# The causal attention of a four-stage transformer kernel, written out in 64 head steps with work of later heads interleaved

### Which function is being tuned?

```
q = jnp.einsum('bsh,he->bse', x, w_q).reshape(b, sq, GROUPS, HPG, KVC)
kv = jnp.einsum('bsh,he->bse', x, w_kv)
k, v = jnp.split(kv, 2, axis=-1)
scores = jnp.einsum('bqgpd,bkgd->bgqpk', q, k) * (SCALE / LAYER_INDEX)
scores = jnp.where(causal[None, None, :, None, :], scores, -jnp.inf)
probs = jax.nn.softmax(scores, axis=-1).astype(x.dtype)
ctx = jnp.einsum('bgqpk,bkgd->bqgpd', probs, v).reshape(b, sq, HEADS * KVC)
return jnp.einsum('bse,eh->bsh', ctx, w_dense)
```

### What was edited?

The first attention gets a function of its own. The steps of all four chunks are one written-out sequence without loops. Scores are made two heads ahead and queries three (before one and two). Keys of one group and values of one tile of 128 tokens are made within the steps of the chunk before they are needed in (six matmuls every fourth step each), not all at the head of a chunk. All query weights are split once and kept; output weights are still loaded and split in every step. The normalisation moves from VectorE to GpSimd, probabilities have three buffers, and values are read in place, without a copy of ScalarE in each step. The exponentials of a head run in two halves, one in each of two steps. The output projection of the head before stays between the transposes and the context, and the queries now stand behind the transposes too. The transposed probabilities and the context's two parts go from two buffers to one.

```diff
-def attention(nc, k, tag, a, mix):
+def causal_attention(nc, k, tag, a):
...
+        three = lambda name, shape, dt=F32: [one(f"{name}{i}", shape, dt) for i in range(3)]
+        xc_high, xc_low = two("xc_high", [P, KT, CH], F32R), two("xc_low", [P, KT, CH], F32R)
...
+        wq_high, wq_low = one("wq_high", [P, HEADS, HID], F32R), one("wq_low", [P, HEADS, HID], F32R)
...
+        probs = three("probs", [P, 2, WIDE])
...
+        y, qk_bank, ov_bank = [k.bank[0], k.bank[1]], k.bank[2], k.bank[7]
...
+        def program(prologue, step, epilogue):
+            prologue()
+            for g in range(ALL):
+                step(g, g // HEADS, g % 4)
+            epilogue()
+        quad_made_in = lambda g: g // 4 + 1
+        tile_made_in = lambda g, c: 4 * (c + 1) + g % HEADS // 4
+        makes_keys = lambda g, b: b == 0 and quad_made_in(g) < QUADS
+        makes_values = lambda c, b: b == 1 and c + 1 < NCH
...
+                def normalise(g):
+                    b = g % 3
+                    pool.wait_ge(inverted, g + 1)
+                    for i in range(2):
+                        rows = probs[b][:, :, AT[i]:AT[i] + SEEN[i]]
+                        last = nc.gpsimd.tensor_tensor(rows, rows, inverse[b][:, i].unsqueeze(2).to_broadcast([P, 2, SEEN[i]]),
+                                                       ALU.mult)
+                    last.then_inc(normed, 1)
...
+                def step(g, c, b):
+                    if g >= 1:
+                        out_weights_low(g - 1)
+                    if g + 1 < ALL:
+                        normalise(g + 1)
+                    if g in (0, 4):
+                        query_weights_low(2 + g // 4)
...
+                def prologue():
+                    keys(0)
+                    values(0, 0)
+                    queries(0)
+                    values(1, 0)
+                    queries(1)
+                    values(2, 0)
+                    scores(0)
+                    queries(2)
+                    values(3, 0)
+                    scores(1)
+                def step(g, c, b):
+                    if g + 2 < ALL:
+                        scores(g + 2)
+                    turn_probs(g)
+                    if makes_values(c, b):
+                        values(tile_made_in(g, c), g)
+                    if g + 3 < ALL:
+                        queries(g + 3)
+                    if g >= 1:
+                        project_out(g - 1)
+                    tiles = 4 * NCH if c + 1 == NCH else tile_made_in(g, c) + (1 if b >= 1 else 0)
+                    context(g, c, tiles)
+                    if makes_keys(g, b):
+                        keys(quad_made_in(g))
+                program(prologue, step, lambda: project_out(ALL - 1))
...
+                def exponentials(g, i):
+                    b = g % 3
+                    act.wait_ge(peaked, g + 1)
+                    for s in range(2):
+                        row = probs[b][:, s, AT[i]:AT[i] + SEEN[i]]
+                        last = nc.scalar.activation(row, row, ACT.Exp, bias=minus_peak[b][:, i, s:s + 1],
+                                                    accum_out=total[b][:, i, s:s + 1])
+                    if i == 1:
+                        last.then_inc(exped, 1)
...
+                def step(g, c, b):
+                    if g >= 1:
+                        take_context(g - 1)
+                        if makes_keys(g - 1, (g - 1) % 4):
+                            take_keys(quad_made_in(g - 1))
+                        out_weights_high(g - 1)
+                    if g + 1 < ALL:
+                        exponentials(g + 1, 1)
+                    if g % HEADS == 0 and c + 1 < NCH:
+                        take_chunk(c + 1)
+                    take_turned(g)
+                    if makes_values(c, b):
+                        take_values(tile_made_in(g, c))
+                    if g + 3 < ALL:
+                        take_queries(g + 3)
+                    if g in (0, 4):
+                        query_weights_high(2 + g // 4)
+                    if g + 2 < ALL:
+                        exponentials(g + 2, 0)
...
+                def step(g, c, b):
+                    if g >= 1:
+                        context_low(g - 1)
+                        if makes_keys(g - 1, (g - 1) % 4):
+                            keys_low(quad_made_in(g - 1))
+                    if g % HEADS == 1 and c:
+                        add_chunk(c - 1)
+                    if g + 2 < ALL:
+                        mask_scores(g + 2)
+                    if g + 1 < ALL:
+                        invert(g + 1)
+                    if g + 2 < ALL:
+                        take_peaks(g + 2)
+                    turned_low(g)
+                    if g % HEADS == 0 and c + 1 < NCH:
+                        chunk_low(c + 1)
+                    if makes_values(c, b):
+                        values_low(tile_made_in(g, c))
+                    if g + 3 < ALL:
+                        queries_low(g + 3)
...
-                    attention(nc, k, tag, a, mix)
+                    causal_attention(nc, k, tag, a)
...
```

More of the change, by code:

```diff
@@ L1425, in _ @@
                 k.route_steps = steps[0]
-def attention(nc, k, tag, a, mix):
[L1436 to L1440, removed]
+def causal_attention(nc, k, tag, a):
+    ALL, QUADS = NCH * HEADS, NCH * HEADS // 4
+    WIDE, AT, SEEN = P + SEQ, (0, P), (P, SEQ)
+    Q0, J_AT = (0, P), (0, SEQ)
+    chunk = lambda c: slice(c * CH, (c + 1) * CH)
     with ExitStack() as ctx:
@@ L1453, in attention @@
[L1453 to L1482, removed]
@@ L1492, in attention @@
[L1492 to L1497, removed]
@@ new lines, in causal_attention @@
+        k_high, k_low = two("k_high", [P, CH], F32R), two("k_low", [P, CH], F32R)
+        v_high, v_low = two("v_high", [P, 4, GROUPS * D], F32R), two("v_low", [P, 4, GROUPS * D], F32R)
+        q_high, q_low = two("q_high", [P, CH], F32R), two("q_low", [P, CH], F32R)
+        probs = three("probs", [P, 2, WIDE])
+        minus_peak, total, inverse = (three(name, [P, 2, 2]) for name in ("minus_peak", "total", "inverse"))
+        pT_high, pT_low = one("pT_high", [P, 2, WIDE], F32R), one("pT_low", [P, 2, WIDE], F32R)
@@ new lines, in causal_attention, with after @@
+        pt_high_done, pt_ready = name("pt_high"), name("pt_ready")
+        ctx_done, o_high_done, o_ready, out_done, y_added = (name(s) for s in ("ctx_done", "o_high", "o_ready", "out_done", "y_added"))
+        def after(eng, sem, count):
+            if count > 0:
+                eng.wait_ge(sem, count)
+        def program(prologue, step, epilogue):
[4 more added lines that the diff above has]
+        quad_made_in = lambda g: g // 4 + 1
@@ L1610, in _, with out_weights_low @@
-                with pool.Fori(0, NCH) as c:
-                    if not mix:
-                        in_low_part(c, 1, 0)
-                    if mix:
-                        with pool.Fori(0, MH) as m:
-                            qk_low_part(c, m, 0)
-                            qk_low_part(c, m, 1)
-                        in_low_part(c, 0, 0)
-                    def step(m, b, first, last):
-                        if not mix and last < 2:
-                            in_low_part(c, m + 1 + b, 1 - b)
-                        if last == 0 and mix and b == 1:
-                            in_low_part(c, m + 1, 0)
-                        out_low_part(c, m, b)
-                        if last == 1:
-                            chunk_low_part((c + 1) & (NCH - 1), c + X0 + 2)
-                    steps(pool, c, step)
+                def out_weights_low(g):
+                    pool.wait_ge(wo_high_done, g + 1)
+                    nc.gpsimd.tensor_tensor(wo[:, 1], wo_raw[:], wo[:, 0].bitcast(F32), ALU.subtract).then_inc(wo_ready, 1)
@@ L1644, in queries @@
-                def queries(c, m, b):
-                    t = turn(c, m)
-                    pe.wait_ge(*before(q_ready, b, t))
-                    if mix:
-                        pe.wait_ge(v_ready[1], t)
-                        pe.wait_ge(circ_ready[b], own(c, m) + 1)
-                        last = nc.tensor.matmul(proj[:], circ_g[b][:], q_all[:, 2 * m + b], start=True, stop=True)
-                    else:
-                        pe.wait_ge(in_split[b], own(c, m) + 1)
-                        for kt in range(KT):
-                            w = slice(kt * P, kt * P + P)
-                            last = product(proj[:], wi_high[b][:, w], wi_low[b][:, w], xc_high[:, kt], xc_low[:, kt],
-                                           kt == 0, kt == KT - 1)
-                    last.then_inc(q_proj[b], 1)
@@ L1673, in scores, with product @@
-                def scores(c, m, b):
-                    t = turn(c, m)
-                    pe.wait_ge(q_ready[b], t + 1)
-                    if mix:
-                        pe.wait_ge(k_ready[b], own(c, m) + 1)
-                    pe.wait_ge(*before(masked, b, t))
```

(150 more changed lines are left out.)

580 lines of the change are left out of this document (111 added, 469 removed).

### Where does the old version spend its time?

One profiled execution on the slowest core, in us unless ns is written; L12 is line 12 of the kernel. 1 busy time (PEld: TensorE's weight loads), 2 busy tenths in 40 slices (PEclk: granted clock), 3 DMA queues, 4 the chain that ended last, 5 costly groups with the idle time before them and its releaser, 6 DMA issues. The chain is left out here.

```text
span 2924.1 us, 47062 instructions
## 1 busy us (share of the span) xinstructions
PE 2665.5 (91%) x13634; PEld 2193.8 (75%) x13634; DVE 1784.5 (61%) x2690; ACT 1415.4 (48%) x2942; POOL 777.0 (27%) x666
## 2 busy tenths in 40 slices
PE   6699978898989799977999997999999997899998
PEld 5588857777777488855777775898999994587776
DVE  5444447686868444556555545777777775555554
ACT  2344437676767444433333332666666663333333
POOL 2320012222222420010343333222222222043343
PEclk7799989999999799988999997999999998899999
DMA  6445521010101145525777761333333321577777
GB/s 218 173 154 193 192 91 29 29 36 24 41 23 39 51 161 192 193 84 145 241 240 241 242 189 33 98 101 101 99 96 101 102 87 45 153 243 241 238 241 227
DMA packets 226987, 396.73 MB, mean 136 GB/s; under 512 B 24968, under 2 KB 54152, under 8 KB 225928
## 3 DMA queue, kind: packets, MB, share of 16 engines
q1 hardware_dynamic: 223048, 386.55, 42.5%
q10 hardware_dynamic: 3840, 8.92, 0.8%
HBM read 327.31 MB, written 68.07 MB: 135 GB/s over the span
## 5 line engine op out<-in xcount | busy, mean ns | idle before, releaser
L914 POOL TENSOR_TENSOR acted_f<-acted_f,w_all_f 128x512 f32<-128x512 f32 x222 | 288.2, 1298 | 603.5 <-ACT acted_f L991 588.5
L2396 POOL TENSOR_TENSOR probs_a<-probs_a,inverse_a 128x512 f32<-128x512 f32 x128 | 130.5, 1041 | 445.2 <-DVE inverse_a L2633 445.2
L783 DVE TENSOR_TENSOR prod_f<-acted_f,banks 128x512 f32<-128x512 f32 x128 | 88.0, 687 | 235.3 <-ACT acted_f L748 235.3
L1030 DVE TENSOR_TENSOR h_tail_f<-prod_f,h_tail_f 48x512 fp32r<-48x512 f32 x111 | 143.0, 1288 | 86.4 <-ACT h_tail_f L999 86.4
L997 ACT ACTIVATE h_high_f<-prod_f 128x512 fp32r<-128x512 f32 x111 | 70.2, 633 | 243.7 <-DVE prod_f L1020 233.5
L934 PE MATMUL banks<-xn_high_f,gu_f 128*128 128x512 f32 (+1 forms) x444 | 175.0, 394 | 0.2 <-DMA gu_f<-expert_split 0.2
L935 PE MATMUL banks<-xn_low_f,gu_f 128*128 128x512 f32 (+1 forms) x444 | 175.1, 394 | 0.0
L936 PE MATMUL banks<-xn_high_f,gu_f 128*128 128x512 f32 (+1 forms) x444 | 173.7, 391 | 0.0
L1022 DVE TENSOR_TENSOR prod_f<-acted_f,banks 48x512 f32<-48x512 f32 x111 | 76.8, 692 | 155.7 <-POOL acted_f L914 155.5
L1588 POOL TENSOR_TENSOR wi_low_a<-w_in_a,wi_high_a 128x256 fp32r<-128x256 f32 x66 | 56.8, 862 | 392.5 <-ACT wi_high_a L1829 392.5
L991 ACT ACTIVATE acted_f<-bank 128x512 f32<-128x512 f32 x111 | 66.4, 598 | 187.1 <-PE bank L936 187.1
(11 more groups left out here) (399 smaller groups left out, 8747.2 us busy)
## 6 DMA issues: line engine op xcount, KB each, us to landing
gu_f<-expert_split SPq DMA_DIRECT2D x333, 256.0 KB, 3.1
dn_f<-expert_split SPq DMA_DIRECT2D x222, 256.0 KB, 3.6
expert_split<-ex_split_f SPq DMA_DIRECT2D x104, 512.0 KB, 3.0
w_all_f<-combine_rows SPq DMA_DIRECT2D x111, 256.0 KB, 3.8
ex_raw_f<-in_split_raw SPq DMA_DIRECT2D x104, 256.0 KB, 3.4
wk_a<-expert_split SPq DMA_DIRECT2D x64, 256.0 KB, 2.7
wv_a<-expert_split SPq DMA_DIRECT2D x32, 512.0 KB, 3.8
wq_a<-expert_split SPq DMA_DIRECT2D x64, 256.0 KB, 2.7
```

The lines of the kernel that those rows point to most:

```text
L914: nc.gpsimd.tensor_tensor(acted[i][z].unsqueeze(1), acted[i][z].unsqueeze(1), w_all[z, bass.ds(n & 1, 1)], ALU.mult).then_inc(weighted[i], 1)
L1030: nc.vector.tensor_tensor(h_tail[GT], prod[1][UT], h_tail[UT].bitcast(F32), ALU.subtract).then_inc(h_split[1], 1)
L2396: last = nc.gpsimd.tensor_tensor(probs[b][:, :, i], probs[b][:, :, i], inverse[b][:, i].unsqueeze(2).to_broadcast([P, 2, SEQ]), ALU.mult)
```

### How long did it take before?

| what | before |
|---|---|
| time, median of three runs | 2931.05 us |
| the profiled execution: its time, its span | 2925.89 us, 2924.1 us |
| granted TensorE clock, mean | 0.955 of full speed |
| busy: TensorE matmul, weight load | 2665.5 us (91%), 2193.8 us (75%) |
| busy: VectorE, ScalarE, GpSimd | 1784.5, 1415.4, 777.0 us |
| the touched attention: first low part of keys, last low part of a context | 430.2 us, 959.1 us |

### What was expected?

TensorE was taken to bound the stage, with holes. 30 us from chunk boundaries plus 30 us from waits within steps, less 2 us back for the longer end and start, gave 2873 us, 8 times in 10 between 2848 and 2905 us.

### What happened to the run time?

New time over old: 0.9698, so faster.

| | before | after |
|---|---|---|
| time, median | 2931.6 us (4 runs, 2930.69 to 2939.88) | 2844.43 us (4 runs, 2841.14 to 2849.21) |
| ratio to before, 95% interval | | 0.9698 (0.9673 to 0.9723) |
| span of the profiled execution | 2924.1 us | 2839.1 us |
| busy matmul, VectorE, ScalarE, GpSimd | 2665.5, 1784.5, 1415.4, 777.0 us | 2637.1, 1688.6, 1339.4, 792.1 us |
| granted TensorE clock, mean | 0.955 | 0.959 |

The kernel is 87 us faster, where 58 us had been forecast (2873 us, from 2848 to 2905, against the 2931.05 us of three runs before). All work but the first attention is the same, and both kernels have 13634 matmul instructions.

A forecast was written before the change was run, and what follows sets the result against it.

The forecast's parts named there:

- TensorE bounds the stage, with holes: In the first attention TensorE is the limit but has gaps: 299 matmuls in 50 us, 42 in a 7.02 us step.
- The boundaries give 30 us: At three chunk boundaries, some 20 us each, key and value matmuls keep 10.8 us; 30 us of pipeline refilling goes in all.
- Half of the wait for the turned probabilities goes, 30 us: Within steps, queries beside the output projection remove half of TensorE's 62.6 us wait for the low part: 30 us.
- Start and end keep their 22 us, 2 us back: The stage's lead-in and first weight split stay some 22 us; a longer end and start cost 2 us.
- Neither GpSimd nor VectorE becomes the limit: In the steps VectorE loses the normalisation (1.20 us for its larger part); GpSimd stays below 4 us of a 7 us step.
- The strongest way to a slower kernel: VectorE or ScalarE, strictly ordered through single buffers, stall TensorE every step: 8.5 us a step, 2963 us; chance of slower 0.05.

### Why the kernel became faster, and the prediction fell short

**The main cause is the order of TensorE's own work in the first attention: independent matmuls now stand in every gap in which it used to wait.** The stage's 64 head steps went from 504.0 to 426.7 us between the first and last of them, 77.3 of the 85.0 us between the two profiled spans; the number of matmuls is the same. Two changes of order did it.

First, within a step. Turned probabilities go from TensorE over ScalarE (high part) and VectorE (low part, 0.95 us) back to TensorE for the context. With only the output projection in between, TensorE waited 62.6 us over the stage. With the queries of a later head there as well it waited 4.3 us, and a step without keys or values went from 6.97 to 6.18 us. With the queries put ahead of the transposes again, and all else of the change kept, the step was back at 6.95 us and the kernel took 2887.1 us instead of 2844.4 us; with that order alone put into the kernel before it took 2897.5 instead of 2929.8 us and a step 6.52 us. The rest, down to 6.18 us, needs the scores two heads ahead: with the scores one head ahead and the exponentials in one step, all else of the change kept, a step took 6.60 us and the kernel 2860.1 us, and TensorE waited 25.1 us at the transposes for normalised probabilities. The parts overlap, since each closes a wait that hides another, so the prices don't add up to the total.

Second, across the chunks. With the values of the next chunk and the keys of the next four heads made inside the steps, and scores and queries running on over the boundary, the interval across it went from 28.8 to 6.3 us, while the 15 steps behind it stayed at 104.3 us (95.0 us in the last chunk, which makes no values). With the chunks taken apart again the boundary took 27.3 us and the kernel 2877.1 us, 32.6 us more. The Trainium skill, Perfetto Trace Analysis, Optimization Strategy, says that where the most contended engine changes over time, interleaving the regimes may help beside optimising each. Interleaving the boundary's work with the steps was worth 32.6 us here, but TensorE was the busiest engine in both: at the drained boundary it was busy for 21.25 of 25 us, with gaps, and VectorE for 10.46 us.

Taking the normalisation off VectorE brought nothing: with it back there the kernel took 2844.7 us. The copy of the values that the change takes off ScalarE was not tried by itself.

Part of the gain came by way of the clock, of which the prediction has nothing. In the kernel before the granted clock fell to the lower of its two levels (1.2 instead of 2.4 GHz) in eight places between 432 and 956 us, at the starts and ends of chunks, just behind gaps of TensorE; by the rows each lacks 1.7 us of full clock, 13.6 us in all. In the changed kernel the clock stayed at 1.00 from 431 us to the end of the steps. With the order of the queries changed alone, two such places made a chunk's last step and the boundary behind it 2.3 us longer than where there was none, 1.2 us each. So an estimate of their share in the 77.3 us is 9 to 14 us; it is contained in the figures for steps and boundaries. That the gaps brought the lower level is read from their order in time and was not tried by itself.

Point by point:

- *TensorE bounds the stage, with holes* held. In the stretch from 600 to 650 us it was busy 46.38 us before and 50.00 us after, with 326 instead of 299 matmuls, while VectorE fell from 41.41 to 33.70 us without being the reason.
- *The boundaries give 30 us* held. They lost 67.4 us in all (86.4 less 19.0 us), and keys and values came into the steps for 8 times 1.4 us in each of three chunks, 33.6 us; 34 us are left. Draining the chunks in the changed kernel cost 32.6 us.
- *Half of the wait for the turned probabilities goes, 30 us:* **this step failed,** by its size. The text feared that masking and peaks of the scores two ahead would hold up VectorE's low part. 58.3 of 62.6 us of waits went, and the common step fell by 0.79 us, not by 0.5. Over the 60 steps within chunks that is 47 us; of these 4 us paid for the three products of keys that came in from the start of the stage, and 43 us are left, where 30 had been counted. The peaks do hold the low part up, by 0.5 us: the high part ended at 601.17 us, and VectorE, which worked through mask, reciprocal and peaks without a gap, began the low part at 601.63 us. But it ended at 602.58 us, and TensorE was busy with queries and projection until the context began at 602.95 us. The terms already in the sum would have said so: two six-matmul products, 2.7 us, against 0.8 us for the high and 0.96 us for the low part leave 0.9 us for such a delay. (Not all of 62.6 us could come back either; the step of 6.18 us is 42 matmuls without a gap.) Of the 17 us by which 77.3 us exceed the forecast 60 us, 13 us were missed here and 4 us at the boundaries.
- *Start and end keep their 22 us, 2 us back:* **this missed as well,** by 12 us. The start became 10.1 us shorter. The 22 us are those from the first low part of keys to the first of turned probabilities (430.2 to 451.8 us); they became 19.0 us. The rest lies ahead of them, between layer norm and first matmul, and was in no term: the weights came 3.3 us sooner, as their transfer was issued 3.1 us sooner, and from their arrival to the first matmul it took 2.5 instead of 6.6 us, as the chunk no longer waits behind them on ScalarE and for 3.57 us on GpSimd. None of these was tried by itself.
- *Neither GpSimd nor VectorE becomes the limit* held: GpSimd is busy 18.09 of 50 us, VectorE 33.70.
- *The strongest way to a slower kernel*, single buffers and strict order at 8.5 us a step, did not come: no step without keys or values, away from the starts of chunks, is longer than 6.19 us.

Together these misses, 17 and 12 us, are 29 us, the distance from the forecast 2873 to the measured 2844 us. The stages outside the touched one shifted by +6.3 and -3.9 us between the two profiled executions, which was not forecast either. The range ended at 2848 us, 4 us above, because its fast side did not allow for both misses.

### What carries over to other kernels?

Where a result must leave the bottleneck engine and come back over two others, count the independent work that stands between the two ends in the engine's own order, and compare it with the hand-over: here moving six matmuls, 1.4 us, from one side of the transposes to the other was worth 32 to 43 us over 64 steps. Then look which wait comes up next: it was the softmax chain, and a second head of lookahead closed it. A pipeline that is drained between outer iterations pays its filling each time, 11 us here, even where all work in it is needed, and a part of it is the clock that falls behind the gaps; and the start of a stage is a term of its own, read from its timeline, not taken to be equal.

### What did the runs show of the hardware?

The same normalisation, 128x512 elements on VectorE, took 1188 ns in the kernel before and 684 ns in the changed kernel with it back on VectorE. Both rows are groups between 450 and 850 us; those of the kernel before:

```profile
L2019 DVE TENSOR_TENSOR probs_a<-probs_a,inverse_a 128x512 f32<-128x512 f32 x48 | 57.0, 1188 | 0.0
L1588 POOL TENSOR_TENSOR wo_low_a<-w_out_a,wo_high_a 128x256 fp32r<-128x256 f32 x48 | 55.7, 1160 | 0.0
```

Before, GpSimd made its low part of the output weights (1160 ns) at the same time. On the timeline the low part ran from 532.97 us for 1.19 us, the normalisation, two instructions together, from 531.99 us for 1.57 us. The same kernel also shows the two apart: at the start of each of the four chunks GpSimd is idle, and there the same two instructions took 1.03 us, all four times, and a low part of output weights with no normalisation beside it took 0.73 us:

```profile
531.99 1.57 DVE L2019 TENSOR_TENSOR probs_a<-probs_a,inverse_a 128x256 f32<-128x256 f32 x2
...
574.36 1.03 DVE L2019 TENSOR_TENSOR probs_a<-probs_a,inverse_a 128x256 f32<-128x256 f32 x2
```

```profile
556.63 0.73 POOL L1588 TENSOR_TENSOR wo_low_a<-w_out_a,wo_high_a 128x256 fp32r<-128x256 f32 x1
```

The Trainium skill, SBUF — State Buffer, Who interferes with whom, states that a VectorE instruction with two SBUF inputs contends with a GpSimd instruction that reads SBUF; the numbers agree with that. No run moved the one against the other and left all else, so the cause rests on these rows. It also means that 0.5 us of VectorE's step in the kernel before was such a delay, and not work; no run here shows that it cost time.
